# Two layers of cross-network sums: x0 loaded by two transfers, another order at the head, VectorE takes work over

## The edit

x0's two copies come by two transfers, one for each half of the partitions, in place of one with a doubled source; `small` comes by ScalarE's queue; w1's first part is loaded ahead of the second part of chunk 1's fields, and chunk 3's fields ahead of the first spread of h. ScalarE's order at the head is another. The low parts of w1's items 2 and 3 are made by VectorE instead of GpSimd. From chunk 2 on ScalarE's relu makes all 128 rows of h and VectorE sums 64 of them by one reduction, in place of ScalarE's eight activations. VectorE's low part of the squares comes two items earlier. The tables of split tiles change: by GpSimd 176 tiles of layer 1 (185 before) and 13 of layer 0 (7), in place 43 (42).

```diff
...
 
-L0_POOL_LOWS = [0, 0, 0, 1, 0, 1, 0, 1, 0, 1, 0, 1, 0, 1, 1, 0]
-L1_POOL_LOWS = [[0, 3, 3, 3], [3, 3, 3, 3], [3, 3, 3, 3], [3, 3, 3, 3], [3, 3, 3, 3], [3, 3, 3, 3], [3, 3, 3, 3], [3, 3, 3, 3], [3, 3, 3, 3], [3, 3, 3, 3], [3, 3, 3, 3], [3, 3, 3, 3], [3, 3, 3, 3], [3, 3, 3, 3], [3, 3, 3, 2], [3, 3, 2, 1]]
-L1_PLACE_LOWS = [[0, 0, 0, 0], [0, 0, 0, 0], [1, 0, 1, 1], [1, 0, 1, 1], [1, 0, 1, 1], [1, 0, 1, 1], [1, 0, 1, 1], [1, 0, 1, 1], [1, 0, 1, 1], [1, 0, 1, 1], [1, 0, 1, 1], [1, 0, 1, 1], [1, 0, 1, 1], [1, 0, 1, 1], [1, 0, 1, 0], [1, 1, 1, 1]]
+L0_POOL_LOWS = [0, 0, 0, 2, 0, 2, 0, 2, 0, 2, 0, 2, 0, 2, 1, 0]
+L1_POOL_LOWS = [[1, 3, 3, 0], [1, 3, 2, 3], [2, 3, 3, 3], [3, 3, 3, 3], [3, 3, 3, 3], [3, 3, 3, 3], [3, 3, 3, 3], [3, 3, 3, 3], [3, 3, 3, 3], [3, 3, 3, 3], [3, 3, 3, 3], [3, 3, 3, 3], [3, 2, 3, 3], [1, 4, 3, 3], [3, 3, 3, 2], [1, 3, 3, 1]]
+
+VECTOR_SUMS0 = [2, 3, 4, 5, 6, 7, 8, 9, 10, 11, 12, 13, 14, 15]
+L1_PLACE_LOWS = [[0, 0, 0, 0], [0, 1, 1, 0], [1, 0, 0, 0], [1, 0, 1, 1], [1, 0, 1, 1], [1, 0, 1, 1], [1, 0, 1, 1], [1, 0, 1, 1], [1, 0, 1, 1], [1, 0, 1, 1], [1, 0, 1, 1], [1, 0, 1, 1], [1, 1, 1, 1], [0, 0, 1, 1], [1, 1, 1, 1], [0, 1, 1, 1]]
 
...
             return 16 * ((c + 1) // 2 if c % 2 else c // 2)
+
+        def vector_sums0_to(c):
+            return sum(vector_sums0[:c + 1])
+
+        def scalar_sums0_to(c):
+            return 2 * (c + 1 - vector_sums0_to(c))
 
...
 
-            twice = bass.AP(fields.tensor, 0, [[0, 2], [N, 32], [1, N]])
-            sp.dma_start(x0, twice).then_inc(x0_loaded, 16)
-            sp.dma_start(small_sb[:], small).then_inc(small_loaded, 16)
+            for half in range(2):
+                sp.dma_start(x0[32 * half:32 * half + 32], fields[0]).then_inc(x0_loaded, 16)
             for k, some in enumerate(W0_PIECES):
...
             sp.dma_start(q_sb[:, 1, 0:3], spread[1, :, 0:3]).then_inc(q1_front_loaded, 16)
+            load_w1(0)
             sp.dma_start(q_sb[:, 1, 3:5], spread[1, :, 3:5]).then_inc(q_loaded[1], 16)
-            for i in range(GROUPS):
+            for i in range(1, GROUPS):
                 load_w1(i)
             load_q(2)
+            load_q(3)
             spread_h(1)
-            load_q(3)
             for c in range(2, CHUNKS):
...
 
-            sp.wait_ge(sum0_ready, 2 * CHUNKS)
+            if scalar_sums0_to(CHUNKS - 1):
+                sp.wait_ge(scalar_sum0_ready, scalar_sums0_to(CHUNKS - 1))
+            if vector_sums0_to(CHUNKS - 1):
+                sp.wait_ge(vector_sum0_ready, vector_sums0_to(CHUNKS - 1))
             sp.dma_start(outT[0:64, :], sum0[H:P, :]).then_inc(stored, 16)
...
             def copy_head_fields():
-                act.wait_ge(x0_loaded, 16)
+                act.wait_ge(x0_loaded, 2 * 16)
                 nc.scalar.activation(x0_r, x0, ACT.Copy).then_inc(x0_high_ready, 1)
...
                 nc.scalar.activation(sq_head[0], a_ps[:], ACT.Square, scale=mask).then_inc(sq_head_ready, 1)
-                for half in range(2):
-                    some = slice(2 * half, 2 * half + 2)
-
-                    if half:
-                        act.wait_ge(z_ready, 1)
-                    else:
-                        act.wait_ge(q0_used, 2)
-                    nc.scalar.activation(q_sb[:, 0, 1 + some.start:1 + some.stop], p_ps[:, some], ACT.Copy).then_inc(q0_copied, 1)
+
+            def copy_q0(half):
+                some = slice(2 * half, 2 * half + 2)
+
+                if half:
+                    act.wait_ge(z_ready, 1)
+                else:
+                    act.wait_ge(q0_used, 2)
+                nc.scalar.activation(q_sb[:, 0, 1 + some.start:1 + some.stop], p_ps[:, some], ACT.Copy).then_inc(q0_copied, 1)
 
...
                         act.wait_ge(p_spread[c % 2][i], p_spread_count(c - 2))
-                nc.scalar.activation(h[:, c % 2], bank0(c)[0:H], ACT.Relu, bias=b0_sb[0:H]).then_inc(h_ready, 1)
+                    if vector_sums0[c - 2]:
+                        act.wait_ge(vector_sum0_ready, vector_sums0_to(c - 2))
+                rows = slice(0, P) if vector_sums0[c] else slice(0, H)
+                nc.scalar.activation(h[rows, c % 2], bank0(c)[rows], ACT.Relu, bias=b0_sb[rows]).then_inc(h_ready, 1)
 
             def sums0(c, half):
+                if vector_sums0[c]:
+                    return
                 act.wait_ge(layer0_done, c + 1)
...
                     last = nc.scalar.activation(row, row, ACT.Relu, bias=b0_sb[H:P], accum_out=sum0[H:P, c * BPC + b:c * BPC + b + 1])
-                last.then_inc(sum0_ready, 1)
+                last.then_inc(scalar_sum0_ready, 1)
 
...
             act.dma_start(picks_sb, picks).then_inc(picks_loaded, 16)
+            act.dma_start(small_sb[:], small).then_inc(small_loaded, 16)
             copy_head_fields()
-            high_w0()
+            copy_q0(0)
             head_square()
...
             round_h()
+            sums0(0, 0)
+            copy_q0(1)
             relu_h(0)
+            high_w0()
             high_w1(1)
-            sums0(0, 0)
             sums0(0, 1)
-
-            for c in range(CHUNKS):
+            high_w1(2)
+            high((1, 0, 0))
+            high((1, 0, 1))
+            fetch_a(2)
+            sums0(1, 1)
+            high_w1(3)
+            relu_h(1)
+            square_highs(2)
+            sums0(1, 0)
+            squares(2)
+            high((1, 0, 2))
+            high((1, 0, 3))
+            fetch_p(1, 0)
+            fetch_p(1, 1)
+            high((0, 2, 0))
+
+            for c in range(1, CHUNKS):
                 high((1, c, 0))
-                if c == 0:
-                    high_w1(2)
-                if c > 0:
+                if c > 1:
                     fetch_p(c, 1)
+                if c + 2 < CHUNKS:
+                    fetch_a(c + 2)
                 if c + 1 < CHUNKS:
...
                 if c + 2 < CHUNKS:
-                    fetch_a(c + 2)
+                    square_highs(c + 2)
                 high((1, c, 1))
-                if c == 0:
-                    high_w1(3)
+                if c + 2 < CHUNKS:
+                    high((0, c + 2, 0))
                 if c + 1 < CHUNKS:
                     sums0(c + 1, 0)
-                if c + 1 < CHUNKS:
-                    sums0(c + 1, 1)
-                if c > 0:
-                    relu1(c - 1)
+                relu1(c - 1)
                 if c + 2 < CHUNKS:
-                    high((0, c + 2, 0))
+                    squares(c + 2)
                 high((1, c, 2))
...
                     fetch_p(c + 1, 0)
-                if c + 2 > 1 and c + 2 < CHUNKS:
-                    squares(c + 2)
+                if c + 1 < CHUNKS:
+                    sums0(c + 1, 1)
                 high((1, c, 3))
-                if c + 2 > 1 and c + 2 < CHUNKS:
-                    square_highs(c + 2)
             relu1(CHUNKS - 1)
...
             for item in ORDER:
-                if item[0:2] == (1, 0):
+                if item in ((1, 0, 0), (1, 0, 1)):
                     low_w1(item[2])
...
                 dve.wait_ge(h_high_ready, 1)
-                nc.vector.tensor_tensor(h_low, h[:, 0], h_high.bitcast(F32), ALU.subtract).then_inc(h_low_ready, 1)
+                nc.vector.tensor_tensor(h_low, h[0:H, 0], h_high.bitcast(F32), ALU.subtract).then_inc(h_low_ready, 1)
 
...
                 nc.vector.scalar_tensor_tensor(wsq[:], w0h[:, 4].bitcast(F32), takes_high, wsq_low[:], ALU.mult, ALU.add).then_inc(wsq_ready, 1)
+
+            def low_w1(i):
+                some = slice(4 * i, 4 * i + 4)
+                dve.wait_ge(w1h_ready, i + 1)
+                nc.vector.tensor_tensor(w1l[:, some], w1f[:, some], w1h[:, some].bitcast(F32), ALU.subtract).then_inc(w1l_back_ready, 1)
+
+            def sums0(c):
+                dve.wait_ge(h_ready, c + 1)
+                nc.vector.tensor_reduce(sum0[H:P, c * BPC:(c + 1) * BPC], h[H:P, c % 2].rearrange("p (b d) -> p b d", d=DIM), AX_X, ALU.add).then_inc(vector_sum0_ready, 1)
 
...
                     place_products(item)
-                if item == (1, 0, 1):
+                if item in ((1, 0, 1), (1, 0, 2)):
+                    low_w1(i + 1)
+                if item == (1, 0, 2):
                     square_weights()
-                if ORDER[n - 3][0] == 0 and ORDER[n - 3][1] > 1:
-                    low_squares(ORDER[n - 3][1])
+                if ORDER[n - 1][0] == 0 and ORDER[n - 1][1] > 1:
+                    low_squares(ORDER[n - 1][1])
                 if (layer, i) == (1, 2) and c > 0:
                     sums1(c - 1)
+                if (layer, i) == (1, 3) and c + 1 < CHUNKS and vector_sums0[c + 1]:
+                    sums0(c + 1)
             if in_place[ORDER[-1]]:
...
 
-                    pe.wait_ge(h_ready, 1 if c == 2 else c)
-                    pe.wait_ge(sum0_ready, 2 if c == 2 else 2 * c)
+                    before = 0 if c == 2 else c - 1
+                    pe.wait_ge(h_ready, before + 1)
+                    if not vector_sums0[before]:
```

(31 more changed lines are left out.)

## What the kernel has to compute

```python
def _cin_forward(inputs, Ws, bs):
    x0 = inputs
    h = inputs
    ...
    for i in range(n_layers):
        z = jnp.einsum('bhd,bmd->bhmd', h, x0).reshape(batch, H * M, dim)
        out = jnp.einsum('bcd,oc->bod', z, Ws[i]) + bs[i][None, :, None]
        out = jax.nn.relu(out)
        if i != n_layers - 1:
            h = out[:, :size // 2, :]
            finals.append(out[:, size // 2:, :])
        else:
            finals.append(out)
    return jnp.sum(jnp.concatenate(finals, axis=1), axis=-1)
```

## The kernel as it stood

| | |
|---|---|
| device time, median of 3 | 269.96 us (269.85 to 270.26) |
| profiled execution, its own time | 269.91 us |
| its span (cores 267.0 to 268.1) | 268.1 us |
| busy: PE / ACT / POOL / DVE | 256.4 / 234.4 / 234.5 / 230.9 us |
| granted TensorE clock, mean | 0.987 |
| ACT L307, layer 0's sums: ACTIVATE x128, mean | 273 ns |
| ACT L307, ACTIVATION_READ_ACCUMULATOR x128, mean | 196 ns |
| DVE L478, layer 1's sums: TENSOR_REDUCE x16, mean | 677 ns |
| TensorE busy in 30:40 us | 8.04 us of 10 |

### One profiled run, no edit

The page is one execution under the profiler, slowest core; times in us unless marked ns, Lnnn a source line. Parts: engine busy times, 40 slices in busy tenths (PEclk is TensorE's granted clock), DMA queues, the critical chain, the costliest instruction groups (busy, mean ns, idle before and its releaser), DMA issues.

```text
span 268.1 us, 3088 instructions; the slowest of 8 cores (267.0 to 268.1 us)
## 1 busy us (share of the span) xinstructions
PE 256.4 (96%) x911; PEld 172.6 (64%) x911; DVE 230.9 (86%) x205; ACT 234.4 (87%) x486; POOL 234.5 (87%) x84
## 2 busy tenths in 40 slices
PE   7499889999999999999999999999999999999994
PEld 2244447676775858576675858677675858677772
DVE  1329988899999999999999999999999999987951
ACT  1367999999999998999899998999899999988921
POOL 1243799999999999999999999999999999998980
PEclk9779999999999999999999999999999999999999
DMA  6970757567371847547382847548382756042000
GB/s 138 303 248 11 160 194 161 193 133 221 77 221 69 183 159 161 193 105 230 86 199 88 184 169 161 191 95 221 99 205 89 165 189 138 19 103 63 0 0 10
DMA packets 12563, 37.76 MB, mean 141 GB/s; under 512 B 1410, under 2 KB 1986, under 8 KB 10754
## 3 DMA queue, kind: packets, MB, share of 16 engines
q1 hardware_dynamic: 12386, 37.27, 52.1%
q0 software_dynamic: 80, 0.13, 0.3%
q10 hardware_dynamic: 80, 0.16, 0.3%
HBM read 21.73 MB, written 0.10 MB: 81 GB/s over the span
## 4 chain that ended last, share of the span: by engine, by line
PE 60%; ACT 19%; DVE 12%; issue 5%; DMA 3%; ACTq 0%; DVEq 0%
PE out L599 16%; PE out L586 11%; PE out L585 11%; PE out L618 11%; ACT zh L289 7%; DVE z L457 6%; ACT out L307 5%; DMA p_sb<-fields 3%; PE out L621 2%; PE out L605 2%; PE out L604 2%; ACT p_ps L319 2%; PE out L529 2%; ACT zh L292 2%; ACT r L325 2%
## 5 line engine op out<-in xcount | busy, mean ns | idle before, releaser
L393 POOL TENSOR_TENSOR zl<-z,zh 128x1536 fp32r<-128x1536 f32 (+2 forms) x70 | 223.9, 3228 | 10.7 <-ACT zh L289 9.3
L457 DVE TENSOR_TENSOR z<-p_ps,q_sb 128x1536 f32<-128x1536 f32 (+1 forms) x63 | 121.6, 1931 | 7.8 <-PE out L599 5.5
L289 ACT ACTIVATE zh<-z 128x1536 fp32r<-128x1536 f32 (+2 forms) x70 | 95.3, 1370 | 8.5 <-DVE z L457 8.5
L585 PE MATMUL out<-zh,w1h 128*128 128x512 f32 x185 | 73.5, 397 | 0.0
L586 PE MATMUL out<-zh,w1l 128*128 128x512 f32 x185 | 73.1, 395 | 0.0
L618 PE MATMUL out<-zl,w1h 128*128 128x512 f32 x185 | 61.4, 439 | 0.7 <-POOL zl L393 0.7
L618 PEld LDWEIGHTS out<-zl,w1h 128*128 128x128 f32 x185 | 34.7, 188 | 17.5 <-issue 9.1
L599 PE MATMUL out<-z,w0f 128*128 128x512 f32 x98 | 44.3, 592 | 0.0
L586 PEld LDWEIGHTS out<-zh,w1l 128*128 128x128 f32 x185 | 34.8, 188 | 8.5 <-issue 0.2
L585 PEld LDWEIGHTS out<-zh,w1h 128*128 128x128 f32 x185 | 34.8, 188 | 8.4 <-issue 0.3
L307 ACT ACTIVATE out<-out,small_sb 64x64 f32<-64x64 f32 x128 | 35.0, 273 | 0.4
(11 more groups left out here) (62 smaller groups left out, 203.2 us busy)
## 6 DMA issues: line engine op xcount, KB each, us to landing
q_sb<-spread SPq DMA_DIRECT2D x14, 1280.0 KB, 9.2
p_sb<-h SPq DMA_DIRECT2D x60, 256.0 KB, 4.4
w1f<-w SPq DMA_DIRECT2D x4, 256.0 KB, 10.3
q_sb<-spread SPq DMA_DIRECT2D x1, 768.0 KB, 8.5
q_sb<-spread SPq DMA_DIRECT2D x1, 512.0 KB, 9.2
p_sb<-w SPq DMA_DIRECT2D x2, 128.0 KB, 7.0
p_sb<-w SPq DMA_DIRECT2D x1, 256.0 KB, 6.8
p_sb<-picks ACTq DMA_DIRECT2D x1, 160.0 KB, 4.1
```

The costliest lines, as they stand in the source:

```text
L289: nc.scalar.activation(zh[:, slot(item), some], z[:, slot(item), some], ACT.Copy).then_inc(zh_ready, 1)
L393: nc.gpsimd.tensor_tensor(zl[:, slot(item), some], z[:, slot(item), some], zh[:, slot(item), some].bitcast(F32), ALU.subtract).then_inc(zl ...
L457: nc.vector.tensor_tensor(z[:, slot(item), 0:n], p.unsqueeze(1).to_broadcast([P, n, N]), q[:, 0:n], ALU.mult).then_inc(z_ready, 1)
L585: nc.tensor.matmul(bank(item), wh[j], zh[:, slot(item), j], start=opens(item, j), stop=False)
```

## Forecast, written ahead of the run

TensorE was taken to bound the middle, busy 16.00 of 16 us. The terms -0.7 - 2.8 - 1.5 - 0.7 + 0.3 + 1.2 summed to -4.2 us, giving 265.8 us, 8 times in 10 between 263.0 and 268.8.

## Measured

The kernel now needs 5.7% more time.

The changed kernel takes 285.41 us (median; 284.42 to 286.56) against 269.90 us before: 1.057 times as long, 95% interval 1.051 to 1.062.

A forecast was written before the change was run, and what follows sets the result against it.

The forecast's parts named there:

- x0's two transfers land near 5 us: Head: x0's copy lands near 5 instead of 8.68 us, layer-0 matmuls start near 10 instead of 12.75; gain 2.8 us.
- these matmuls run nearer to full clock: Head: first eight layer-0 matmuls, 5.59 us before, take about 3.7 at full clock; 1.5 us more gained.
- The earlier loads keep the gain of the head: After the head: earlier loads and w1's divided low parts keep the gain, trim TensorE's 2 us idle in 30:40 by 0.7.
- The squares' low part made two items earlier gains 0.7 us: Middle: TensorE's wait for the squares' low part, 1.2 us in all, shrinks; gain 0.7 us.
- VectorE's and GpSimd's new work costs 1.2 us: Middle: VectorE gains 0.68 us a chunk, GpSimd about 1.1 per odd chunk, both near full; charged 1.2 us.
- -0.7 - 0.7 + 0.3 + 1.2: In us: closer squares -0.7, idle time in 30:40 -0.7, two fewer split tiles +0.3, VectorE's and GpSimd's added work +1.2.
- Freeing ScalarE of layer 0's sums returns little: Middle: 3.75 us a chunk freed on ScalarE, which does not bound the kernel, so that alone returns little.
- The strongest way to the other side: GpSimd's lag costs some six pairs 5 us and x0 lands no sooner: 272 us; chance of slower overall 0.09.
- the lag's 5 us: Middle: GpSimd needs 30.6 us for two chunks against about 29.8 of matmul; if not absorbed, some six pairs lose 5 us.

## Review

### Why the prediction was wrong

The prediction was 265.8 us, a gain of 4.2; measured were 285.4 us against 269.9. The main cause is TensorE's clock. Loading x0 by two transfers lets the first layer-0 product matmuls begin at full clock, while on the kernel before they began at half clock after the engine had stood idle for x0. About 4 us after that start (3.5 to 4.9 us on the cores profiled) the granted clock falls to 0.81 on most cores and comes back only between 170 and 175 us. That the start at full clock brings this on is shown from four sides: x0's load put back alone brought the clock back to 0.97 to 0.99 and 10.9 of 15.5 us; the two transfers alone, in the kernel before, cost 13.2 us at a clock of 0.89; the changed kernel without warm-up (three matmuls on zeros at the start), with x0 as early but the product matmuls beginning at half clock, took 270.35 us at 0.987; and the kernel before with seven warm-up matmuls instead of three, x0 as late as ever, took 285.6 us at 0.893. At 0.81 a pass takes 0.26 us instead of 0.23, an estimated 17.7 us over the 160 us; cores that kept the clock in the same execution took 265 to 266 us instead of 282. How the start leads to the fall is open: cores 6 and 7 began at full clock as well and kept it.

The level agrees with a warning in the Trainium skill, "TensorE: Matmul & The Clock Gate", section "Seeing it yourself": a peak-current limiter sets the clock to 13/16 once three cores of a die run dense matmuls on data that is not all zeros or all ones. The traces here do not agree with two things it states, that the whole die is taken and that the limit holds while the load lasts: cores 6 and 7 were never held at 0.81 beside cores 4 and 5 at 0.81, and the clock returned before 180 us with TensorE busy 52.00 of the next 52 us. Nor does every dense all-core load meet it: the kernel before runs at 1.00 from 20 us on.

Point by point:

- x0's two transfers land near 5 us and the first product matmuls start near 10 instead of 12.75, worth 2.8 us: right and more. On the eight cores the copy that waits for x0 started at 4.0 to 4.5 us instead of 7.5 to 8.7, the matmuls at 8.0 to 9.1 instead of 11.2 to 12.8.
- With TensorE's idle time ahead of them nearly closed, these matmuls run nearer to full clock, worth 1.5 us: the step that failed. The gain came (3.70 us for eight matmuls instead of 5.59), but the same full-clock start brings the 0.81 clock and a loss of some 17 us. The prediction took the half clock at the start for a pure cost, and knew of only one way in which the clock could be lower. Where the clock stayed, the step and the one before it hold: with the two transfers alone in the kernel before, the pairs of cores that kept the clock took 262.2 to 263.8 us, where the kernel before takes 267.0 to 268.1 us.
- The earlier loads keep the gain of the head and trim TensorE's idle time in 30:40 by 0.7 us: missed in the main. On core 7 that idle time went from 2.0 to 0.5 us, but ScalarE's new order puts four summing activations and a copy ahead of the small matmuls that spread layer 0's h (the picks of p); TensorE idles 1.2 to 1.7 us there, and on some cores the clock then goes to half. With the copy put ahead again the kernel gained 3.8 us with x0 late, and 2.9 us (270.35 to 267.43) with x0 early and no warm-up. About 2.5 us of it is the order itself, as cores whose clock stayed at full lost them too; the half clock adds 0.6 to 1.0 us. This is why cores that kept the clock gained only 2 us.
- The squares' low part made two items earlier gains 0.7 us, VectorE's and GpSimd's new work costs 1.2 us: right in kind. The squares' wait of 1.2 us went, 1.3 us of waiting for GpSimd came, and with the order mended TensorE issued 658 matmuls in 56:232 us where the kernel before issued 660. The terms for all that follows the first eight product matmuls (-0.7 - 0.7 + 0.3 + 1.2) come to 0.1 us; measured, with the order mended, were 0.2 to 0.5 us. What each term is worth by itself no run shows.
- Freeing ScalarE of layer 0's sums returns little: right, its busy time fell from 171.3 to 144.0 of 176 us with no gain.
- The strongest way to the other side was named as GpSimd's lag with an x0 that lands no sooner, 272 us. It was not that; the real way was not among the rivals. The 272 us also keep the 1.5 us that hang on an early x0; without them the prediction's own terms, with the lag's 5 us in place of the 1.2, give about 274.

### What to carry to other kernels

Ask of every change at the head of a kernel on all cores at which clock TensorE will enter its first matmuls on real data, and look at the granted clock of every core, not of one, after it. Warm-up matmuls and an earlier input are not free: here three matmuls on zeros cost 15 us. On an engine that others wait for, keep the small copy that releases TensorE ahead of sums that nobody waits for; here that order was worth 2.5 us on cores whose clock stayed, and 3.1 to 3.5 us where the idle time was followed by half clock.

### What the hardware showed that was not expected

- A third level of the clock, 0.81, neither of the two of 1.2 and 2.4 GHz: entered 3.5 to 4.9 us after the start of product matmuls that began at full clock, and left after some 160 us of unbroken load. It reached all eight cores, or all but one or two pairs (0 and 1, 2 and 3, 6 and 7 in different executions).
- The three kernels that met it (the changed one, the one before with two transfers, the one before with seven warm-ups) met it in all 12 executions on record, and began their products at full clock: where profiled, the first eight took 3.7 to 4.1 us. The five that did not, in none of 45 executions, began them at half clock, the first eight in 4.8 to 6.7 us, and rose on the way, and then ran just as densely at 1.00 for over 230 us. Whether it is the abrupt step, or how close together the cores take it, is open; it was not tried. Why pairs of cores are spared is open too.
- Equal idle time did not always lower the clock: after 1.54 us of it, with x0's load put back, five cores went to half clock and three did not.
- With a doubled source the copy that waits for x0 (128 KB) started at 7.5 to 8.7 us on the eight cores; with two transfers of 64 KB and nothing else changed, at 4.0 to 5.0 us.
- The granted clock of a window reads 1.00 until the first change on record. The kernel without warm-up shows 1.00 there while its first eight matmuls take 5.53 us; their duration tells the real speed.
